# Attention with experts on Trainium2: the exponentials' causal mask added in PSUM by TensorE, and the second-layer weights loaded behind three tiles' rows

### Which function is being tuned?

```python
def attn(x, ...):                              # x: 32 x 256 x 128
    kv_c = x @ W_kv
    kv_c = kv_c * rsqrt(mean(kv_c * kv_c) + EPS) * g_kv
    q_c = x @ W_q
    q = concat([heads(q_c @ W_qdec, 8), rope(heads(q_c @ W_qrope, 32))])
    k = concat([heads(kv_c @ W_kdec, 8), rope(heads(x @ W_krope, 32))])
    v = heads(kv_c @ W_vdec, 8)
    scores = where(causal, einsum('bhqd,bhkd->bhqk', q, k) * scale, -inf)
    return merged(einsum('bhqk,bhkd->bhqd', softmax(scores), v)) @ W_o

def ffn(x, ...):                               # 8 experts, hidden 512, top 2
    top_w, top_i = top_k(softmax(x @ gate_w.T), 2)
    top_w = top_w / (top_w.sum() + 1e-9)
    h = gelu(einsum('td,ndh->tnh', x, w1) + b1)
    out_all = einsum('tnh,nhd->tnd', h, w2) + b2
    return (take(out_all, top_i) * top_w).sum(1)

x = layernorm(x + attn(x))
x = layernorm(x + ffn(x))
```

### What does the change do?

The selects of GpSimd on the exponentials are gone, with their semaphore. In each of the 12 units of a batch TensorE adds a transposed mask (0 or -1e30, `causal_t`, BF16) to the scores in PSUM before ScalarE takes the exponential: one more matmul of 256 columns in 8 units and of 512 in 4. The product with the values waits for the exponentials instead of the selects. GpSimd makes `causal_t` once at the start. In the experts' stage the second-layer weights' load (2.1 MB) is no longer issued from ScalarE's queue behind the biases, but from SyncE's queue, after the row loads of tiles 0, 1 and 2.

```diff
--- before.py
+++ after.py
@@ -29,7 +29,7 @@
 UNITS = 12
 STACK = 12 * 16
 NWEIGHTS = 14
-NCONSTS = 20
+NCONSTS = 22
 
 
 E = 8
@@ -142,6 +142,7 @@
         ident16 = sb("ident16", [P, P], F16)
         identb = sb("identb", [P, P], BF16)
         causal = sb("causal", [P, 4, P], BF16)
+        causal_t = sb("causal_t", [P, 4, P], BF16)
         neghalf = sb("neghalf", [P, 2], F32)
         p1 = sb("p1", [P, H, P], F32)
         weights_sb = p1[:, :, :].rearrange("p h t -> p (h t)")[:, 0:weights.shape[1]]
@@ -252,7 +253,6 @@
         max_row_in = ring_sems("max_row_in")
         exp_in = sem("exp_in")
         exp_done = sem("exp_done")
-        masked = sem("masked")
         pv_done = sem("pv_done")
         oT_copied = sem("oT_copied")
         o_ready = sem("o_ready")
@@ -360,6 +360,7 @@
                 for m in (ident, ident16, identb):
                     made(g.memset(m[:, :], 0.0))
                 made(g.memset(causal[:, :, :], 0.0))
+                made(g.memset(causal_t[:, :, :], 0.0))
                 made(g.memset(v_aug[:, :, :, :, :], 0.0))
                 made(g.memset(below[:, :], 1.0))
                 made(g.memset(ones[:, :], 1.0))
@@ -375,6 +376,8 @@
                 made(g.affine_select(out=causal[:, :, :], in_=causal[:, :, :], compare_op=ALU.is_ge, fill=-1e30,
                                      base=0, pattern=[[0, 4], [-1, P]], channel_multiplier=1))
 
+                made(g.affine_select(out=causal_t[:, :, :], in_=causal_t[:, :, :], compare_op=ALU.is_ge, fill=-1e30,
+                                     base=0, pattern=[[0, 4], [1, P]], channel_multiplier=-1))
                 made(g.affine_select(out=below[:, :], in_=below[:, :], compare_op=ALU.is_gt, fill=0.0, base=0,
                                      pattern=[[1, P]], channel_multiplier=-1))
 
@@ -401,15 +404,6 @@
                     g.tensor_tensor(parts[:, b.par, 0, 1, 2 * n:2 * n + 2, :],
                                     rope_sum[:, n].rearrange("p (g t) -> p g t", g=2),
                                     parts[:, b.par, 0, 0, 2 * n:2 * n + 2, :], ALU.subtract).then_inc(k_lo_made, 1)
-
-                def mask(b, a):
-                    exps, = counts(pool, UNITS * b.idx + 3 * a + 3)
-                    pool.wait_ge(consts_made, NCONSTS)
-                    wait(pool, exp_done, exps)
-                    for k, tile in enumerate((p0[:, 4 * a:4 * a + 4, 0:P], p1[:, 4 * a:4 * a + 4, :])):
-                        ins = g.affine_select(out=tile, in_=tile, compare_op=ALU.is_ge, fill=fill0, base=0,
-                                              pattern=[[0, 4], [1, P]], channel_multiplier=-1)
-                        ins.then_inc(masked, 1)
 
                 def rstd_kv_of(b):
                     reads, used = counts(pool, 4 * b.idx + 4, b.idx)
@@ -445,19 +439,13 @@
                             out=xs_dram, out_offset=bass.IndirectOffsetOnAxis(ap=row_no[:, b.slot, k, r:r + 1], axis=0),
                             in_=x1[:, b.slot, k, r], in_offset=None).then_inc(scattered[b.slot], 16)
 
-                fill0 = g.to_reg(0.0)
-
                 def step(at):
                     if b := at(3):
                         rstd_kv_of(b)
-                    if b := at(-1):
-                        mask(b, 2)
                     if b := at(-2):
                         rstd1_of(b)
                     if b := at(3):
                         rope_sum_of(b, 0)
-                    if b := at(-1):
-                        mask(b, 3)
                     if b := at(-4):
                         scatter(b, 0)
                     if b := at(3):
@@ -465,16 +453,12 @@
                         rope_sum_of(b, 1)
                     if b := at(4):
                         x_lo(b)
-                    if b := at(0):
-                        mask(b, 0)
                     if b := at(3):
                         k_lo(b, 1)
                     if b := at(3):
                         rope_sum_of(b, 2)
                     if b := at(-4):
                         scatter(b, 1)
-                    if b := at(0):
-                        mask(b, 1)
                     if b := at(3):
                         rope_sum_of(b, 3)
                 run_steps(pool, NB, step, period=2 * RING)
@@ -993,15 +977,21 @@
                     if r < 2:
                         for k in range(2):
                             h = 4 * grp + 2 * r + k
-                            ins = t.matmul(bank[:, k * T:(k + 1) * T], ks[:, h, 0:P], qs[:, h, :], start=True, stop=True)
+                            t.matmul(bank[:, k * T:(k + 1) * T], ks[:, h, 0:P], qs[:, h, :], start=(k == 0), stop=False,
+                                     skip_group_check=True)
+                        ins = t.matmul(bank.rearrange("p (h t) -> p h t", h=2)[:, :, 0:P], identb[:, :],
+                                       causal_t[:, 0:2, :], start=False, stop=True, skip_group_check=True)
                     else:
                         for k in range(4):
                             h = 4 * grp + k
-                            ins = t.matmul(bank[:, k * P:(k + 1) * P], ks[:, h, P:T], qs[:, h, P:T], start=True, stop=True)
+                            t.matmul(bank[:, k * P:(k + 1) * P], ks[:, h, P:T], qs[:, h, P:T], start=(k == 0), stop=False,
+                                     skip_group_check=True)
+                        ins = t.matmul(bank, identb[:, :], causal_t[:, :, :].rearrange("p a t -> p (a t)"),
+                                       start=False, stop=True, skip_group_check=True)
                     ins.then_inc(exp_in, 1)
 
                 def pv(b, half):
-                    pe.wait_ge(masked, b.idx * 8 + 4 * half + 4)
+                    pe.wait_ge(exp_done, b.idx * UNITS + 6 * half + 6)
                     if half == 0:
                         wait(pe, resid_made, b.idx)
                     else:
@@ -1234,6 +1224,8 @@
                 fill(sp, 0)
 
                 def step(at):
+                    if (b := at(4)) and b.idx == 3:
+                        sp.dma_start(w2_sb[:, :, :, :], w2.rearrange("e (c p) d -> p e c d", p=P)).then_inc(w2_in, 16)
                     if (b := at(4)) and b.idx == 5:
 
                         sp.dma_start(xs_dram[E * room(N):].rearrange("(r p) c -> p r c", p=P),
@@ -1324,7 +1316,6 @@
                                  (b2_sb[:, :, :].rearrange("p e c -> p (e c)"),
                                   b2.rearrange("e c -> (e c)").partition_broadcast(P))):
                     act.dma_start(dst, src).then_inc(biases_in, 16)
-                act.dma_start(w2_sb[:, :, :, :], w2.rearrange("e (c p) d -> p e c d", p=P)).then_inc(w2_in, 16)
                 act.wait_ge(w1_in, 16 * (E // 2))
                 for e in range(0, E, 2):
                     a.activation(w1_split[:, e:e + 2, 0], w1_raw[:, e:e + 2], ACT.Copy).then_inc(w1_hi, 1)
```

### What did one profiled run look like?

How to read it: one execution, slowest core, us unless ns; L and a number is a source line. 1 busy time by engine, 2 the same in 40 slices (tenths; PEclk the granted TensorE clock), 3 DMA queues, 4 the chain that set the end, 5 groups by cost and what they waited for, 6 DMA issues and landing times. The chain is left out here.

```text
span 1204.9 us, 31498 instructions
## 1 busy us (share of the span) xinstructions
PE 926.0 (77%) x9667; PEld 755.3 (63%) x9760; DVE 859.5 (71%) x2010; ACT 697.7 (58%) x1684; POOL 863.7 (72%) x1029
## 2 busy tenths in 40 slices
PE   2689888888787888878888888887039999999500
PEld 2467666666665666656666666565039999999500
DVE  5789899999998999989999999964332111111175
ACT  2356656556555565555565656554057777777376
POOL 5667678887776777868877887755518777778575
PEclk9999889999998999989999999997569999999855
DMA  1656345544553443535434553430383232222365
GB/s 51 146 108 122 80 96 129 121 99 90 117 120 92 114 94 93 124 91 129 99 90 116 124 111 89 102 86 28 126 190 81 80 87 83 82 82 64 100 185 166
DMA packets 141342, 126.13 MB, mean 105 GB/s; under 512 B 13312, under 2 KB 109840, under 8 KB 141168
## 3 DMA queue, kind: packets, MB, share of 16 engines
q1 hardware_dynamic: 129024, 100.74, 36.1%
q0 software_dynamic: 8640, 17.97, 4.8%
q10 hardware_dynamic: 3504, 5.28, 1.6%
HBM read 32.23 MB, written 24.31 MB: 47 GB/s over the span
## 5 line engine op out<-in xcount | busy, mean ns | idle before, releaser
L546 ACT ACTIVATE p<-ps_exp 128x512 f32<-128x512 f32 x384 | 229.9, 601 | 226.8 <-PE ps_exp L996 154.4
L395 POOL TENSOR_TENSOR rope_sum<-rope_cos,rope_sin 128x512 f32<-128x512 f32 x128 | 162.8, 1273 | 68.2 <-DVE rope_sin L722 63.8
L678 DVE TENSOR_REDUCE row_max<-ps_max 128x2 f32<-128x512 f32 x256 | 173.9, 680 | 28.6 <-PE ps_max L975 28.2
L410 POOL TENSOR_SCALAR_AFFINE_SELECT p<-p 128x512 f32<-128x512 f32 x256 | 175.1, 708 | 22.1 <-ACT p L546 21.8
L1295 POOL DMA_INDIRECT y_dram<-ys,xs x142 | 139.0, 979 | 47.3 <-issue 42.2
L1457 DVE TENSOR_TENSOR ys<-ps_y,b_sb 128x256 f32<-128x256 f32 x71 | 30.2, 425 | 196.8 <-PE ps_y L1530 195.7
L444 POOL DMA_INDIRECT xs_dram<-x,row_no x128 | 129.5, 1012 | 32.9 <-issue 31.2
L1530 PE MATMUL ps_y<-w_sb,hid 128*128 x1136 | 138.5, 275 | 1.2 <-ACT hid L1351 1.2
L1530 PEld LDWEIGHTS ps_y<-w_sb,hid 128*128 128x128 f32 x1136 | 132.3, 192 | 2.4 <-issue 1.7
L1351 ACT ACTIVATE hid<-ps_h,b_sb 128x256 f32<-128x256 f32 x284 | 111.6, 475 | 13.5 <-PE ps_h L1519 13.4
L973 PE MATMUL ps_max<-k_stack,q_stack 120*128 120x256 f16 x512 | 102.3, 282 | 17.0 <-issue 7.5
(11 more groups left out here) (188 smaller groups left out, 2324.9 us busy)
## 6 DMA issues: line engine op xcount, KB each, us to landing
k_stack<-parts SPq DMA_DIRECT2D x96, 256.0 KB
q_stack<-parts SPq DMA_DIRECT2D x96, 256.0 KB
xs<-xs_dram SPq DMA_DIRECT2D x71, 132.0 KB, 2.3
y<-y_dram SPq DMA_DIRECT2D x32, 256.0 KB, 3.4
k_stack<-parts SPq DMA_DIRECT2D x96, 64.0 KB
q_stack<-parts SPq DMA_DIRECT2D x96, 64.0 KB
x_in<-x SPq DMA_DIRECT2D x32, 128.0 KB, 5.4
x_res<-x SPq DMA_DIRECT2D x32, 128.0 KB, 5.2
```

Source lines behind the costliest of these rows:

```text
L395: g.tensor_tensor(rope_sum[:, s], rope_cos[:, s], rope_sin[:, s], ALU.add).then_inc(sum_done, 1)
L410: ins = g.affine_select(out=tile, in_=tile, compare_op=ALU.is_ge, fill=fill0, base=0, pattern=[[0, 4], [1, P]], channel_multiplier=-1)
L546: a.activation(dst, ps_exp[:, u % 2], ACT.Exp, scale=SCALE).then_inc(exp_done, 1)
L678: v.tensor_reduce(row_max[:, 1, h:h + 2], ps_max[:, u % 2].rearrange("p (h t) -> p h t", h=2), AX.X, ALU.max).then_inc(max_done, 1)
```

### How long did it take before?

| | us | PE | DVE | ACT | POOL | granted PE clock | GB/s |
|---|---|---|---|---|---|---|---|
| median of 3 runs | 1201.45 | | | | | | |
| profiled execution, own time | 1206.66 | | | | | | |
| its span, and busy us in it | 1204.9 | 926.0 | 859.5 | 697.7 | 863.7 | 0.918 | 105 |
| 200 to 330 us (attention) | 130 | 108.3 | 127.6 | 75.9 | 102.5 | 0.99 | 108 |
| 460 to 590 us (attention) | 130 | 107.7 | 122.2 | 73.9 | 99.2 | 0.95 | 105 |
| 870 to 900 us (experts' start) | 30 | 9.4 | 9.3 | 13.9 | 2.6 | 0.59 | 218 |
| 900 to 1000 us (experts) | 100 | 98.9 | 18.1 | 75.5 | 79.5 | 1.00 | 81 |

### What happened to the run time?

Change in run time: -4.3%.

The changed kernel takes 1150.86 us (median of 4 runs, 1149.91 to 1152.62), against 1201.53 us for the kernel before beside it: 50.7 us less, ratio 0.957 (95% interval 0.9539 to 0.96).

The account below looks back on a forecast made before the run. VectorE was taken to bound the attention stage, and only the start to count in the experts' stage. The sum was 1201.5 - 19 (attention) - 3.5 (experts' start) = 1179 us, range 1160 to 1201.

Parts of the forecast that it names:

- What bounds the stage: Attention stage: VectorE sets the pace, busy 127.6 of 130 us (98%) between 200 and 330 us, TensorE 108.3.
- What the selects cost VectorE: Attention stage: without selects, VectorE's small operations stretch less, about 1.1 us at the compare, some 0.4 elsewhere, 1.5 per batch.
- What TensorE's masks cost: Attention stage: 12 mask matmuls add 1.7 us per batch to TensorE's 21.0 busy; half of VectorE's gain lost to waits.
- The two together: Attention stage: VectorE's gain less new waits, 0.6 us per batch x 32 = 19 us gained.
- The weights' load: Experts' start: first rows land 5.7 us earlier, second-layer weights 2 us after the second layer could start; 3.5 us gained.
- The strongest counter-case: Attention stage: in-order TensorE makes VectorE wait for score banks, 0.4 us per batch net, about 1210 us; slower given 0.14.
- The rival reading: Attention stage, theory set up after the traces: the gain is the product with the values no longer waiting for selects.

### Why was the prediction right in direction and wrong in size?

The main cause of the gain is that VectorE, which sets the pace in the attention stage, is held up less by GpSimd. VectorE's small operations on SBUF stretch when GpSimd is at work: before the change a compare of 128x128 elements took 2.39 us where the next one, of the same shape, takes 0.28, and after it 1.00 us. With the eight selects per batch put back on GpSimd, writing a tile that nobody reads, the changed kernel took 1197.0 us instead of 1150.9 (1200.6 for the kernel before beside it), and VectorE's busy time per batch went back from 21.8 to 24.0 us (24.3 before the change) with the same 157 instructions in three batches. The compare went back to 2.10 us, and the four other operations that had become shorter went back to what they took before the change.

The Trainium skill (SBUF — State Buffer, Who interferes with whom) describes this: VectorE shares one pair of SBUF ports with GpSimd as an exclusive lock, an instruction with two SBUF inputs contends with a GpSimd instruction that reads SBUF, and the loser "fully blocks". The traces here agree: in four kernels the compare with both inputs in SBUF, 1.0 to 2.4 us long, ends 0.14 to 0.16 us after GpSimd's rope sum, while the row maxima, read from PSUM, stay at 0.68 us with and without the selects. Two things go beyond the case of two SBUF inputs: a cast with one, of the row numbers, took 0.39 us before and 0.17 after, and the compare was held also by a GpSimd operation that started 0.98 us after it. A reduction of 128x128 elements in SBUF stayed at 0.27 us. That it is a lock of ports, and not another kind of hold, no run here tells.

Point by point:

- **What bounds the stage** was VectorE, and so it was: 72.8 of 73.8 us busy in three batches before the change, and 65.3 of 68.7 after it.
- **What the selects cost VectorE** was put at 1.5 us per batch: 1.1 at the compare and 0.4 at the rest. This term was mis-sized. VectorE's busy time fell by 2.5 us per batch. The compare alone gave 1.39 us; picking the rows, normalising, the row numbers and the membership gave 0.46, 0.24, 0.22 and 0.18 more. With the selects taken away and no other mask, the kernel took 1136.6 us, 63.9 us or 2.0 us per batch less. The order of GpSimd's work alone is worth something: with every select kept and one pair moved behind the third rope sum, the kernel took 1187.5 us instead of 1200.6.
- **What TensorE's masks cost** was called half of VectorE's gain, as a guess and not from a row. Half of 1.5 us would be 0.75 us; the sum kept 0.6 us per batch and so gave up 0.9. This step failed too. Without the masks the period was 22.35 us, with them 22.90: 0.55 us per batch, 18 us in all. VectorE's idle time grew by 0.47 us of it; from 200 to 720 us VectorE stood idle before its row maxima for 29.2 us with the masks and 16.5 without. TensorE's busy time was put at 1.7 us per batch more; in those three batches it is 63.4 us with the masks and 60.6 without, 0.9 us per batch, but the trace with the masks shows only 24 matmuls more where 36 were added, so the 1.7 is neither shown nor refuted. With idle selects on GpSimd, the masks and the moved weights the kernel took 1197.0 us, with the old selects and the moved weights alone 1198.8 us: the masks, together with a product that waits for no select, cost nothing that can be seen while GpSimd holds VectorE up. What each of the two does there was not tried.
- **The two together:** 2.0 - 0.55 us instead of 0.6 us per batch, 46 us instead of 19. A quarter of the gross gain was lost to TensorE, not 60%.
- **The weights' load** was put at 3.5 us, with the first rows landing in 2.3 us and the second layer then waiting 2 us for the weights, whose transfer was put at 7.2 us. The rows took 2.2 us, but the weights took 10.2 us from issue to landing and TensorE waited 3.4 us for them. From the last scatter to the first second-layer matmul three profiled kernels with the load moved took 33.1 to 33.6 us and three with it in place 36.2 to 36.7, so 3.1 us were gained: the way was right and the sum close, the wait too short. With the load moved alone the kernel took 1198.8 us against 1200.6, which is not clear of no change.
- **The strongest counter-case**, that TensorE turns its masks into waits of VectorE until the time is 1210 us, named a cost that is real but a quarter of the gain.
- **The rival reading**, that the product with the values gains by not waiting for selects, is refuted by the idle selects: it had that gain and took 1197.0 us.

### What carries over to other kernels?

When VectorE sets the pace and runs small operations on SBUF, compare the duration of each small one with an undisturbed one of its shape (in the drain of the pipeline, for instance): the excess is what GpSimd may cost, although the waits show nothing. Work taken off GpSimd then pays on VectorE even where GpSimd is no limit, and it can be paid for on an engine with idle time; moving the work within GpSimd's order, tried once here, gave 13 us for one pair of selects, where removing all four pairs gave 64; about half of what that move took away came back, since the moved pair met other operations. Sum that excess over all operations before halving anything by guess.

### What did the runs show of the hardware that was not expected?

The hold can chain: one compare was held through two GpSimd operations in a row, 2.39 us, although GpSimd's second one had not started when the compare did (418.80 and 419.78 us). VectorE did not get in between them.

Issuing an indirect DMA on GpSimd seems to hold VectorE as well: in the kernel after, the membership's operation of 128x16 elements ends at 410.70 us, 0.03 us before GpSimd's issue that started at 409.39, and takes 0.41 us where it takes 0.17 in the drain; that issue takes 1.34 us where others take 0.96. With one pair of selects moved, a product of 128x128 elements in SBUF on VectorE that starts at 414.78 us ends at 415.37, 0.16 us after the end of such an issue, and takes 0.59 us instead of 0.28. This was read from the traces and not tried by itself.
